# Value products of two steps in one PSUM bank, by an 18-column operand

### Which function is being tuned?

```python
def _L1_attn_ref(x, Wq, Wk, Wv, Wo):
    ...
    q = split_heads(x @ Wq.T)
    k = split_heads(x @ Wk.T)
    v = split_heads(x @ Wv.T)
    q_norm_sq = jnp.sum(q * q, axis=-1, keepdims=True)
    k_norm_sq = jnp.sum(k * k, axis=-1)[:, :, None, :]
    qk = jnp.einsum('bhnd,bhmd->bhnm', q, k)
    diff_sq = jnp.maximum(q_norm_sq + k_norm_sq - 2.0 * qk, 0.0)
    denom = jnp.maximum((1.0 - CURV * q_norm_sq) * (1.0 - CURV * k_norm_sq), 1e-06)
    cosh_arg = jnp.maximum(1.0 + 2.0 * CURV * diff_sq / denom, 1.0)
    distance = jnp.where(cosh_arg > 1.0, jnp.arccosh(jnp.maximum(cosh_arg, 1.0 + 1e-12)), 0.0)
    attn = jax.nn.softmax(-distance, axis=-1)
    out = jnp.einsum('bhnm,bhmd->bhnd', attn, v)
    out = out.transpose(0, 2, 1, 3).reshape(b, n, d)
    return out @ Wo.T
```

### Which lines change?

The operand va of one head grows from 9 to 18 columns. In even groups the values and the ones stand in the first 9 columns and zeros in the others, in odd groups the other way round. The products of two successive steps accumulate in the same bank psO, so that after both it holds 18 rows for each head position. The copy, the four transposes and the release of psO then come once for two steps, and the output after them does two reciprocals and two multiplications. GpSimd clears the whole of va and writes the ones for each group, and the copy of the values of a batch is made in four pieces.

```diff
-        va = st.sb("va", [P, TILES, HEADS, VW])
+        va = st.sb("va", [P, TILES, HEADS, 2 * VW])
...
-            rs = s.sb("rs", [P, CH, HPG])
+            rs = s.sb("rs", [P, 2, CH, HPG])
...
-                            pe.wait_ge(v_ready, b)
+                            pe.wait_ge(v_ready, G * b)
...
-                        pe.wait_ge(v_ready, BATCH)
+                        pe.wait_ge(v_ready, G * BATCH)
+                        pe.wait_ge(clean, 4 + G)
...
-                            else:
-                                pe.wait_ge(o_copied, it)
+                            elif it % 2 == 0:
+                                pe.wait_ge(o_copied, it // 2)
                         for i in range(HPG):
-                            mm = pe.matmul(psO[32 * i:32 * i + VW, :], va[:, CH * (it // G) + c, HPG * (it % G) + i, :],
+                            mm = pe.matmul(psO[32 * i:32 * i + 2 * VW, :], va[:, CH * (it // G) + c, HPG * (it % G) + i, :],
                                            t[:, (2 * it + form) % T_QUADS, 2 * half + i // 2, SEQ * (i % 2):SEQ * (i % 2) + SEQ],
-                                           start=(c == 0), stop=(c == CH - 1))
+                                           start=(it % 2 == 0 and c == 0), stop=(it % 2 == 1 and c == CH - 1))
...
                     def turn_out(it):
-                        pe.wait_ge(o_copied, it + 1)
-                        if it >= 1:
-                            pe.wait_ge(o_ready, it)
+
+                        two = it // 2
+                        pe.wait_ge(o_copied, two + 1)
+                        if two >= 1:
+                            pe.wait_ge(o_ready, 2 * two)
...
-                        if due(n, TURN_AT) is not None:
+                        if due(n, TURN_AT) is not None and due(n, TURN_AT) % 2 == 1:
...
-                            act.wait_ge(clean, 4)
+                            act.wait_ge(clean, 3)
...
-                    pool.memset(va[:, :, :, DH:DH + 1], 1.0).then_inc(clean, 1)
+                    pool.memset(va[:, :, :, :], 0.0).then_inc(clean, 1)
+                    pool.wait_ge(clean, 4)
+                    for g in range(G):
+                        at = VW * (g % 2) + DH
+                        pool.memset(va[:, :, HPG * g:HPG * g + HPG, at:at + 1], 1.0).then_inc(clean, 1)
...
-                        if it >= 1:
-                            dve.wait_ge(o_turned, it)
+                        if it >= 2:
+                            dve.wait_ge(o_turned, it // 2)
                         dve.tensor_copy(oT[:, :], psO[:, :]).then_inc(o_copied, 1)
...
-                        dve.reciprocal(rs[:, :, :], hd[:, :, :, DH]).then_inc(rs_ready, 1)
-                        dve.wait_ge(rs_ready, it + 1)
-                        b, g = it // G, it % G
-                        dve.tensor_tensor(xn[:, CH * b:CH * b + CH, 32 * g:32 * g + 32].rearrange("p c (i d) -> p c i d", i=HPG), hd[:, :, :, 0:DH],
-                                          rs[:, :, :].rearrange("p c (i a) -> p c i a", a=1).to_broadcast([P, CH, HPG, DH]), ALU.mult).then_inc(o_ready, 1)
+                        for n in range(2):
+                            dve.reciprocal(rs[:, n, :, :], hd[:, :, :, VW * n + DH]).then_inc(rs_ready, 1)
+                        for n in range(2):
+                            dve.wait_ge(rs_ready, it + n)
+                            b, g = it // G, it % G - 1 + n
+                            dve.tensor_tensor(xn[:, CH * b:CH * b + CH, 32 * g:32 * g + 32].rearrange("p c (i d) -> p c i d", i=HPG), hd[:, :, :, VW * n:VW * n + DH],
+                                              rs[:, n, :, :].rearrange("p c (i a) -> p c i a", a=1).to_broadcast([P, CH, HPG, DH]), ALU.mult).then_inc(o_ready, 1)
...
-                        dve.tensor_copy(va[:, CH * b:CH * b + CH, :, 0:DH], psV[:, :].rearrange("p (c h d) -> p c h d", c=CH, h=HEADS)).then_inc(v_ready, 1)
+                        dve.wait_ge(clean, 4)
+                        for g in range(G):
+                            at, mine = VW * (g % 2), slice(HPG * g, HPG * g + HPG)
+                            dve.tensor_copy(va[:, CH * b:CH * b + CH, mine, at:at + DH],
+                                            psV[:, :].rearrange("p (c h d) -> p c h d", c=CH, h=HEADS)[:, :, mine, :]).then_inc(v_ready, 1)
...
-                        if due(n, COPY_AT) is not None:
+                        if due(n, COPY_AT) is not None and due(n, COPY_AT) % 2 == 1:
                             copy_out(due(n, COPY_AT))
-                        if due(n, OUTPUT_AT) is not None:
+                        if due(n, OUTPUT_AT) is not None and due(n, OUTPUT_AT) % 2 == 1:
                             output(due(n, OUTPUT_AT))
```

More of the change, by code:

```diff
@@ L2895, in copy_out @@
                         dve.wait_ge(used, CH * (it + 1))
-                        if it >= 1:
-                            dve.wait_ge(o_turned, it)
+                        if it >= 2:
+                            dve.wait_ge(o_turned, it // 2)
                         dve.tensor_copy(oT[:, :], psO[:, :]).then_inc(o_copied, 1)
                     def output(it):
-                        dve.wait_ge(o_turned, it + 1)
+                        dve.wait_ge(o_turned, it // 2 + 1)
                         hd = psT[:, :].rearrange("p (c i v) -> p c i v", c=CH, i=HPG)
-                        dve.reciprocal(rs[:, :, :], hd[:, :, :, DH]).then_inc(rs_ready, 1)
-                        dve.wait_ge(rs_ready, it + 1)
-                        b, g = it // G, it % G
-                        dve.tensor_tensor(xn[:, CH * b:CH * b + CH, 32 * g:32 * g + 32].rearrange("p c (i d) -> p c i d", i=HPG), hd[:, :, :, 0:DH],
-                                          rs[:, :, :].rearrange("p c (i a) -> p c i a", a=1).to_broadcast([P, CH, HPG, DH]), ALU.mult).then_inc(o_ready, 1)
+                        for n in range(2):
[5 more added lines that the diff above has]
+                                              rs[:, n, :, :].rearrange("p c (i a) -> p c i a", a=1).to_broadcast([P, CH, HPG, DH]), ALU.mult).then_inc(o_ready, 1)
                     def add_batch(b):
```

### What did one profiled run look like?

How to read it: one execution, slowest core, us unless ns; L and a number is a source line. 1 busy time by engine, 2 the same in 40 slices (tenths; PEclk the granted TensorE clock), 3 DMA queues, 4 the chain that set the end, 5 groups by cost and what they waited for, 6 DMA issues and landing times. The chain is left out here.

```text
span 1266.5 us, 16784 instructions
## 1 busy us (share of the span) xinstructions
PE 946.7 (75%) x5214; PEld 468.2 (37%) x5214; DVE 950.0 (75%) x2076; ACT 789.3 (62%) x1041; POOL 572.7 (45%) x510
## 2 busy tenths in 40 slices
PE   5886964699998529994668857798888769358295
PEld 2444341455554419994311011121111112037195
DVE  5676778688884467776879879899999998956522
ACT  4303656266666304441556999999999999953032
POOL 0003200022222026662258598887888888310166
PEclk9887986599999659997765566555556665667589
DMA  6000000231110127773161000001100000021163
GB/s 191 15 1 1 0 1 18 92 87 55 38 38 2 59 79 224 238 228 112 52 194 59 26 25 25 25 25 34 40 25 25 25 25 1 0 75 50 55 191 94
DMA packets 62776, 80.72 MB, mean 64 GB/s; under 512 B 15125, under 2 KB 40139, under 8 KB 62560
## 3 DMA queue, kind: packets, MB, share of 16 engines
q1 hardware_dynamic: 53616, 67.33, 17.9%
q0 software_dynamic: 4336, 9.19, 2.3%
q10 hardware_dynamic: 4736, 3.15, 0.8%
HBM read 64.54 MB, written 15.34 MB: 63 GB/s over the span
## 5 line engine op out<-in xcount | busy, mean ns | idle before, releaser
L2848 POOL TENSOR_TENSOR hb_t<-hb_t,hb_r 128x512 f32<-128x512 f32 x248 | 356.2, 1474 | 78.0 <-ACT hb_r L2643 52.2
L2861 DVE TENSOR_SCALAR hb_dpos<-hb_psR 128x1024 f32<-128x1024 f32 x128 | 155.7, 1217 | 20.4 <-PE hb_psR L2568 14.9
L2592 PE MATMUL hb_psO<-hb_t,ha_va 128*9 128x512 f32 x512 | 111.2, 967 | 67.6 <-ACT hb_t L2678 61.1
L2869 DVE SCALAR_TENSOR_TENSOR hb_t<-hb_psR,hb_dpos 128x1024 f32<-128x1024 f32 x128 | 155.1, 1211 | 0.0
L2577 PE MATMUL hb_psR<-ha_q,ha_k 20*128 20x512 bf16 x256 | 125.2, 588 | 31.9 <-DVE hb_dpos L2861 31.9
L2164 ACT ACTIVATE ga_att<-ga_psB 128x512 f32<-128x512 f32 (+3 forms) x256 | 100.8, 454 | 67.7 <-PE ga_psB L2090 47.8
L2568 PE MATMUL hb_psR<-ha_q,ha_k 78*128 78x512 bf16 x256 | 124.5, 588 | 9.6 <-DVE hb_t L2869 3.6
L2185 DVE TENSOR_REDUCE ga_nm<-ga_psA 128x1 f32<-128x128 f32 (+3 forms) x256 | 113.0, 484 | 21.9 <-PE ga_psA L2068 20.5
L2678 ACT ACTIVATE hb_t<-hb_t 128x4096 f32<-128x4096 f32 (+2 forms) x32 | 111.2, 3523 | 0.0
L2035 POOL TENSOR_SCALAR_AFFINE_SELECT ga_att<-ga_att 128x512 f32<-128x512 f32 x48 | 30.4, 634 | 134.0 <-ACT ga_att L2164 134.0
L2878 DVE SCALAR_TENSOR_TENSOR hb_r<-hb_t 128x1024 f32<-128x1024 f32 x52 | 86.5, 1664 | 2.8 <-POOL hb_t L2848 2.8
(11 more groups left out here) (488 smaller groups left out, 2069.3 us busy)
## 6 DMA issues: line engine op xcount, KB each, us to landing
m2x_e_w<-in_L_ffn_W_dram SPq DMA_DIRECT2D x78, 256.0 KB
m1x_e_w<-in_L_ffn_W_dram SPq DMA_DIRECT2D x23, 256.0 KB
ga_q<-qx SPq DMA_DIRECT2D x48, 96.0 KB
ha_q<-hqx SPq DMA_DIRECT2D x48, 96.0 KB
ha_k<-hkx SPq DMA_DIRECT2D x48, 96.0 KB
hy_fwd<-in_const_fwd_dram SPq DMA_DIRECT2D x1, 2048.0 KB
f_down<-in_L_ffn_W_dram ACTq DMA_DIRECT2D x4, 512.0 KB, 4.3
hsx<-hp_aparts SPq DMA_DIRECT2D x6, 288.0 KB
```

The lines of the kernel that those rows point to most:

```text
L2592: mm = pe.matmul(psO[32 * i:32 * i + VW, :], va[:, CH * (it // G) + c, HPG * (it % G) + i, :], t[:, (2 * it + form) % T_QUADS, 2 * half + ...
L2848: half_sum = pool.tensor_tensor(tt, tt, rr, ALU.add)
L2861: dve.tensor_scalar(dpos[:, n % 2, :], psR[:, dist_slot(n), :, :].rearrange("p i t -> p (i t)"), 0.0, None, ALU.max).then_inc(dpos_ready, 1)
L2869: dve.scalar_tensor_tensor(out=unit(t, n), in0=psR[:, side_slot(n), :, :].rearrange("p i t -> p (i t)"), scalar=CAP, in1=dpos[:, n % 2, :] ...
```

### How long did it take before?

| | |
|---|---|
| median of 3 runs | 1268.97 us |
| span of the profiled execution | 1266.5 us |
| TensorE busy over the span | 946.7 us (75%) |
| VectorE busy | 950.0 us (75%) |
| ScalarE busy | 789.3 us (62%) |
| GpSimd busy | 572.7 us (45%) |
| value products (L2592), 512 groups | 111.2 us |
| copy of psO (L2898), each of 16 | 0.675 us |
| transpose of oT (L2604), each of 64 | 0.42 us, median |

### What was predicted before the run?

The prediction took ScalarE to set the pace, so nothing from the loop; the ends gave 1268.97 + 1.6 + 0.4 - 1.5 + 0.7 + 0.55, about 1270.5 us, range 1265.5 to 1275.0.

### Did it help?

The edit hardly moved the run time (+0.29%).

The changed kernel took 1272.40 us (median of 20 runs) against 1268.26 us for the kernel before (20 runs beside it). The ratio is 1.0029, with a 95% interval of 1.0019 to 1.0039: slower by 2.4 to 4.9 us. The spans of the two profiled executions are 1271.6 and 1266.5 us.

What follows compares the result with a forecast made beforehand.

Steps and rivals of the forecast that it cites:

- Nothing from the loop, because ScalarE is full: Steady loop: work removed from VectorE and TensorE runs under ScalarE's unbroken chain (busy 79.84 of 80 us), so no gain.
- The clearing holds the normalisations until it ends, +1.6 us: Stage start: GpSimd's clearing of 4608 elements, about 5 us, may hold VectorE's first normalisations; charged +1.6 us.
- The value copy in four pieces, +0.4 us: Stage start, ahead of the first loads: four pieces at 0.28 us take 1.11 us instead of 0.68, +0.4 us.
- The doubled output, +0.55 us: End of the loop: another multiplication of 0.29 us and a like reciprocal add 0.55 us.
- The last three chunks of value products start 1.5 us earlier: Loop's end: second chunk starts at 1112.61 instead of 1114.08, -1.5 us; lower TensorE clock may take back half, +0.7.
- That the output work doubled in every second step might make ScalarE wait: Loop: ScalarE waits for VectorE, 8 times 0.55 us more, about 1274.9 us; chance of slower 0.09.

### Why was the prediction right in its range and wrong at the loop's end?

The forecast was 1270.5 us with a range of 1265.5 to 1275.0 and 0.87 on no change over 0.5%. The kernel took 1272.40 us, slower by 0.29% (0.19 to 0.39). The range held, but the rise was 4.1 us between the medians where 1.5 was forecast, and it is clear of zero. The forecast's own terms add up to 1.75, so 1270.7 us. That the number came this near is in part luck: the start and the doubled output were charged about 1.2 us too much, and the last chunks at the end of the loop 2.3 us too little.

The main cause of the measured outcome: the change takes work from engines that don't set the pace in the loop of the hyperbolic attention, so it gains nothing there, and costs 2.8 us of the 4.1 at the two ends of that stage. 1.2 us come at the start, mostly because GpSimd's larger clearing holds VectorE's normalisations (3.40 us instead of 1.11). 1.7 us come at the end, because TensorE idles where the copy and turn had been and does the last value products at its lower clock (5.30 us instead of 3.34). With products that nobody reads put into that idle time the end shrank by 3.46 us and the kernel took 1268.29 us.

- Nothing from the loop, because ScalarE is full: right. From ScalarE's first root to its last exponential it took 454.80 us before and 454.76 after, and between 454.75 and 454.79 in the six variants that were run. VectorE was busy 405.30 us of it instead of 414.22 and idled the rest.
- The clearing holds the normalisations until it ends, +1.6 us: right in mechanism and in size where it strikes (the first turned tiles were copied 1.60 us later), and less at ScalarE's first root. The clearing took 3.93 us where about 5 had been estimated. With the clearing alone added to the kernel before, the first root came 1.03 us later. With a clearing that pauses for the normalisations, they took 1.11 us again. The Trainium skill, in "SBUF — State Buffer", section "Who interferes with whom", says that VectorE and GpSimd share a port pair as an exclusive lock: against a VectorE instruction in a two-port mode, which an operation of the normalisation's kind (tensor_scalar) can enter, whoever issues first has the pair for its whole instruction and the other is blocked. The trace agrees for one long clearing: a normalisation of 0.34 us took 2.71 and ended with it. Beyond one instruction the runs show more: with 18 clearings of 0.30 us in a row a normalisation took 3.04 us, so here it waited through many of them, and the measurement decides. In which mode the normalisation works, no run here shows.
- The value copy in four pieces, +0.4 us: right in sign, about half in size. The four took 0.87 us instead of 0.68.
- The doubled output, +0.55 us: too large. The second reciprocal and the second multiplication overlap the first: 0.37 us for two where one took 0.26, and 0.49 where one took 0.29. From the last copy to the next turn that made 0.19 us (2.08 before, 2.27 after).
- The last three chunks of value products start 1.5 us earlier, "of which a TensorE at the lower clock may take back half": this is the step that failed. They did start 1.41 us earlier after ScalarE's end, but they took 1.96 us longer and the projection behind them 0.91 us longer, 2.87 us where 0.7 was charged. The early start left a gap of 2.45 us without a product ahead of them, and the granted clock from ScalarE's end to the last addition was 0.65, where it had been 0.86. With the last two steps taken apart again that end took 9.60 us (9.50 before, 11.17 changed), and with TensorE kept busy 7.71 us at a granted clock of 1.00. The Trainium skill, in "TensorE: Matmul & The Clock Gate", section "Why this matters for your kernels", advises against longer idle gaps between bursts of products in the middle of a kernel, because TensorE then goes back to its lower clock. The trace agrees in direction: TensorE idled for 3.36 us, did one chunk, idled for 2.45 us, and then took 5.30 us for products that took 2.77 with the idle time filled.
- That the output work doubled in every second step might make ScalarE wait, for 1274.9 us, the way named for a slower kernel: it did not happen. ScalarE was busy 79.83 of 80 us in a stretch of the loop, as before (79.84).

What stays open: the 1.3 us that the stage does not account for, and small parts of its start. In the profiled executions the two stages behind it took about 1.8 us longer after the change, though nothing in them changed. The delay began where TensorE was granted 0.84 of full speed in one stretch of 5 us of the kernel before and 0.50 in the changed one. All six variants were late there too, by 1.6 to 2.6 us, also with only the clearing added, and there is but one trace of the kernel before to compare them with. Outside the stage single executions differ by more than that: in the eight traces the stage begins between 602.89 and 607.72 us, though nothing ahead of it differs, and all that follows it takes between 241.2 and 244.3 us. The shortest of these is the variant with both causes undone, although it was late at that place too. Whether the delay comes from the moment at which the stage begins, or from the one execution that was profiled, no run here tells apart. Nor does one say why that variant is still at 1.0015 (1.0001 to 1.0030), with a stage 0.55 us shorter than before. At the start, 0.61 us of the late first root remain with the pausing clearing alone: 0.27 stand already when the value copies have ended, and the other 0.34 are not explained.

### What carries over to other kernels?

Look for the engine that is full in the stretch where a change acts: with two copies and turns merged VectorE was busy 8.9 us less and TensorE had 28 products fewer, and the loop kept its 454.8 us. Then look at the ends, where another engine sets the time: work removed from TensorE in front of a last burst can leave an idle gap, and the burst after it may then run at half the clock (5.30 us here against 2.77), so "it may start earlier" is priced with the duration at the lower level. A clearing that seems to fit GpSimd's idle time is free only if it holds no work of VectorE: here the normalisations took 3.40 us instead of 1.11. Place it where VectorE pauses or let it pause itself; cutting it into pieces that follow each other without a gap didn't help.

### What did the runs show of the hardware that wasn't expected?

Eighteen GpSimd clearings of 0.30 us, one behind the other, kept a VectorE normalisation of 0.34 us waiting for 3.04 us; with GpSimd pausing at that moment it took its usual 0.34. In that run VectorE's statistics ran beside a clearing and took their usual 0.86 us, so not every VectorE instruction is held. The operand's width, 9 or 18 columns, doesn't show in the value products: 1.90 and 1.91 us for a chunk at the lower clock, 2.76 us (kernel before with the clearing added) and 2.77 us for three chunks at the full one. And 22 products that nobody reads, 5.1 us of TensorE's time, made the end of the loop 3.46 us shorter.
